# Own rows normalised on ScalarE, and residual and bias summed in memory by adding transfers

## The chip, the cores and the metric

The kernel runs on the eight cores of one Trainium2 chip. Every core runs the same program on its own part of the data. The metric is the device time of the slowest core in microseconds (us). In the rows PE is TensorE (PEld its weight loads), DVE is VectorE, ACT is ScalarE, POOL is GpSimd, SP is SyncE, which here only issues transfers. SPq, ACTq and POOLq are transfers issued by SP, ACT and POOL.

## The reference

The input x has 2 sequences of 8192 rows with 1024 columns. What is computed (weights and biases are inputs):

```
xn   = layernorm(x)                                   # per row, eps 1e-5
# first branch: linear attention and a gelu MLP
r    = rmsnorm(xn) ; q, k, v = r @ qkv_w.T            # 16 heads of 64
q, k = exp(-q*q/2), exp(-k*k/2)
out  = (q @ (k.T v)) / (q . sum(k) + 1e-6)            # per head, over the whole sequence
x1   = xn + gamma * (out @ proj_w.T + proj_b)
hd   = gelu(rmsnorm(x1) @ conv1_w.T + conv1_b)
a    = x1 + gamma * (hd @ conv2_w.T + conv2_b)
# second branch: three linear layers whose operands are rounded to fp4 in blocks of 16
f    = Q(silu(Q(xn) @ Q(w_gate).T) * (Q(xn) @ Q(w_up).T)) @ Q(w_down).T
y    = x + a + f
```

So the result is the sum of x, x1, gamma*(conv2 product), gamma*conv2_b and f. Below, "residual" is x, and "conv2 bias" is gamma*conv2_b.

## The kernel before

Four cores share a sequence. Each reads all 64 tiles of 128 rows of it (its own 16 tiles last) for k and v, and computes the output of its own 16 tiles (2048 rows) alone. The program is a list of **beats**; every engine walks through the same list in order and does its part of each beat, with semaphores between the engines. An engine that waits holds up all that stands behind it on that engine.

- 64 **kv** beats: load a tile, layernorm statistics on DVE, normalised bf16 copy on ACT, a transposing transfer issued by SP (xT), projection to k and v on PE, phi on ACT, and k.T v on PE. In the same beats the fp4 rounding of weights and own rows runs as **items**: DVE scales and rounds a 128x1024 tile, ACT takes magnitudes, POOL multiplies the scale back in (`out`) and stores it.
- **fin** and 8 **qn** beats: queries, and the first group of 512 own rows.
- 16 **proj** beats, one per own tile t. PE projects the attention output (`proj_half`, with one extra matmul per half for the bias row `gpb`). POOL normalises the own tile `xo` into `x1` (`x_norm`), DVE adds the product (`add_x1`), ACT takes the row norm (`row_rms`), DVE scales to `xn2` (`scale_xn2`), and ACT stores it (`xn2_store`, tensor xn2d). `xn2` has two buffers, so `row_rms` of tile t waits until the store of tile t-2 has landed. POOL then adds x1 and x (`x_sum`) and stores the sum to `oad`; the buffer of `xo` comes free when that store has landed. There are six `xo` buffers (four for the first ten tiles) and three `x1` buffers.
- 22 **unit** beats (gate and up products of the second branch), mixed with **conv1** and **conv2** beats. Ahead of conv1, ACT and POOL fold scales into the conv weights (`c1_fold`, `c2_fold`); SP loads these weights (`cw_load`, tile `cst`) into memory that the tiles of the proj beats used, and waits for those. A conv2 beat is two halves of 16 matmuls on PE, and after each one matmul of `ones1` with the row `gc2b`, which adds the conv2 bias. DVE adds the result to `oat`, loaded from `oad` by POOL and stored back there.
- **down** beats: the last product, added to `oad` and written to y.

At the very start POOL loads gamma and the two bias rows into one buffer `rowt`, one after the other, and multiplies each by gamma. `rowt` lies in the second of four `xT` buffers, and `xT_load` for tiles 4 to 7 waits until both products are done (`G_row`, 2).

## Time and profile before

| | us |
|---|---|
| runs of the kernel before | 1472.65, 1479.37, 1490.36 (median 1479.37) |
| the profiled execution, its own time | 1477.23 |
| its span on the slowest core (core 1) | 1475.3 |
| span of the other cores | 1464.7 to 1474.2 |
| mean granted TensorE clock, all cores | 0.972 to 0.977 of full speed |
| busy in the span: PE, DVE, ACT, POOL | 1342.7 (91%), 1054.7 (71%), 689.0 (47%), 543.6 (37%) |

A busy PE is not a PE at its peak, because matmuls overlap; how long a stretch of them takes is read from the start of one group to the start of the next. The share of an engine over the whole span mixes stages with different limits, so the stages are looked at one by one. In the time of core 1 the kv beats end at about 554 us, the proj beats of PE lie between 595 and 720, the units begin at 720, conv1 at 810, conv2 at 899, and down at 1315.

### The profile page before, as it was taken

The page shows a single profiled execution, that of the slowest core. Times are in us where ns is not written, and L with a number is a line of the kernel's source. Part 1 is how long each engine was busy: PE and PEld are TensorE (multiplying, and loading weights), DVE is VectorE, ACT ScalarE, POOL GpSimd, SP SyncE. Part 2 cuts the span into 40 slices and gives each one's busy share as a digit, 9 for nine tenths or more (in the row PEclk, how much of TensorE's full clock was granted, in tenths as well). Part 3 has the DMA queues.
Part 4 walks back from the last instruction along what each step waited for, and adds up shares of the span by engine and source line. Part 5 has one row for each costly group of instructions (what it writes and reads, how often), then busy time and mean ns, then how long its engine had stood idle before and what let it go on. Part 6 is the DMA issues. An engine that isn't in the chain of part 4 may idle for free.

```text
span 1475.3 us, 20701 instructions; the slowest of 8 cores (1464.7 to 1475.3 us)
## 1 busy us (share of the span) xinstructions
PE 1342.7 (91%) x6496; PEld 611.6 (41%) x6496; DVE 1054.7 (71%) x1256; ACT 689.0 (47%) x1017; POOL 543.6 (37%) x474
## 2 busy tenths in 40 slices
PE   2799999888899999888778879999999999999998
PEld 1344444433444444333233334444444456444443
DVE  3588888788999993798469999899798966111111
ACT  4477768555688867666272433235324522300000
POOL 3324343555433341467626563444343332100000
PEclk9999999999999999999989989999999999999999
DMA  9698889878654339589982635534434169895981
GB/s 280 202 241 216 253 241 189 235 205 205 194 140 132 85 97 250 132 211 236 237 274 90 155 107 135 153 93 108 108 115 121 51 118 190 175 190 138 185 176 72
DMA packets 273867, 248.39 MB, mean 168 GB/s; under 512 B 224848, under 2 KB 224864, under 8 KB 273760
## 3 DMA queue, kind: packets, MB, share of 16 engines
q1 hardware_dynamic: 234768, 113.85, 37.5%
q0 software_dynamic: 30928, 108.05, 23.0%
q10 hardware_dynamic: 8064, 25.17, 5.9%
q8 instruction: 54, 0.88, 0.3%
q14 instruction: 53, 0.43, 0.1%
HBM read 129.56 MB, written 64.49 MB: 132 GB/s over the span
## 4 chain that ended last, share of the span: by engine, by line
PE 44%; DVE 18%; DMA 15%; issue 12%; ACT 4%; POOL 3%; SPq 2%; DVEq 0%; ACTq 0%; POOLq 0%
PE ps L1470 15%; PE ps L1517 8%; PE ps L1499 8%; PE ps L1488 5%; DVE val L1034 5%; DMA val<-w_gate 4%; DVE scl L1019 4%; DMA xn2d<-xn 3%; PE ps L1317 3%; DMA val<-w_up 3%; PE ps L1350 2%; DVE scl L1022 2%; SPq L607 2%; DVE bnb L985 2%; POOL out L1186 2%
## 5 line engine op out<-in xcount | busy, mean ns | idle before, releaser
L1317 PE MATMUL ps<-w,xT 128*128 128x512 bf16 x2048 | 468.1, 386 | 42.6 <-ACT vext L790 21.9
L1186 POOL TENSOR_TENSOR out<-val,scl 128x1024 bf16<-128x1024 f32 x126 | 246.0, 1952 | 520.5 <-DVE val L1037 520.3
L1470 PE MATMUL ps<-rg,xqT 128*128 128x512 bf16 (+1 forms) x1536 | 316.4, 366 | 31.3 <-DVE val L1130 29.6
L1317 PEld LDWEIGHTS ps<-w,xT 128*128 128x128 bf16 x2048 | 199.3, 99 | 283.7 <-issue 69.1
L1470 PEld LDWEIGHTS ps<-rg,xqT 128*128 128x128 bf16 x1536 | 150.1, 99 | 193.2 <-issue 47.7
L1027 DVE TENSOR_TENSOR val<-val,inv 128x1024 f32<-128x1024 f32 x126 | 186.4, 1480 | 13.9 <-DVE inv L1025 0.9
L814 ACT ACTIVATE mag<-val 128x1024 f32<-128x1024 f32 x126 | 132.5, 1052 | 107.5 <-DVE val L1027 104.7
L1037 DVE SCALAR_TENSOR_TENSOR val<-mag,val 128x1024 f32<-128x1024 f32 x126 | 167.9, 1332 | 13.8 <-DVE val L1034 0.9
L1034 DVE SCALAR_TENSOR_TENSOR val<-mag,val 128x1024 f32<-128x1024 f32 x126 | 167.3, 1328 | 12.3 <-ACT mag L814 12.3
L1019 DVE TENSOR_REDUCE scl<-val 128x64 f32<-128x1024 f32 x126 | 152.0, 1206 | 29.0 <-DMA val<-w_gate 15.3
L1517 PE MATMUL ps<-wd,hqT 128*128 128x512 bf16 x704 | 154.0, 382 | 2.1 <-DMA hqT<-hqd 2.1
L739 ACT ACTIVATE xn<-xb,nall,rall 128x1024 bf16<-128x1024 f32 x64 | 79.2, 1241 | 108.8 <-DVE nall L1002 99.9
L936 ACT ACTIVATE val<-ps 128x512 f32<-128x512 f32 (+1 forms) x96 | 53.2, 560 | 159.6 <-PE ps L1470 152.4
L1488 PE MATMUL ps<-x2T,c 128*128 128x512 bf16 x512 | 116.1, 382 | 10.8 <-ACT hdT L956 10.8
L1499 PE MATMUL ps<-c,hdT 128*128 128x512 bf16 x512 | 115.9, 379 | 1.8 <-ACT hdT L956 0.9
L1144 DVE TENSOR_TENSOR yo<-ps,yo 128x512 f32<-128x512 f32 x32 | 22.1, 692 | 132.4 <-PE ps L1517 132.4
L1517 PEld LDWEIGHTS ps<-wd,hqT 128*128 128x128 bf16 x704 | 69.1, 98 | 86.7 <-issue 5.0
L985 DVE BATCH_NORM_STATS2 bnb<-xb 128x6 f32<-128x512 f32 x128 | 79.5, 680 | 35.5 <-DMA xb<-x_all 35.5
L790 ACT CAST vext<-ps 128x512 bf16<-128x512 f32 x128 | 73.4, 575 | 18.5 <-PE ps L1317 18.5
L1488 PEld LDWEIGHTS ps<-x2T,c 128*128 128x128 bf16 x512 | 49.4, 98 | 75.3 <-issue 19.0
L1025 DVE RECIPROCAL inv<-scl 128x64 f32<-128x64 f32 x126 | 69.7, 553 | 13.0
L1022 DVE TENSOR_SCALAR scl<-scl 128x64 f32<-128x64 f32 x126 | 69.3, 550 | 13.4
(91 smaller groups left out, 1227.2 us busy)
## 6 DMA issues: line engine op xcount, KB each, us to landing
xb<-x_all SPq DMA_DIRECT2D x64, 512.0 KB, 5.6
cst<-conv_wT SPq DMA_DIRECT2D x32, 512.0 KB, 7.0
val<-w_gate POOLq DMA_DIRECT2D x22, 512.0 KB, 6.0
val<-w_up POOLq DMA_DIRECT2D x22, 512.0 KB, 6.1
val<-w_down POOLq DMA_DIRECT2D x22, 512.0 KB, 5.1
hqd<-out POOLq DMA_DIRECT2D x44, 256.0 KB, 2.9
xo<-x_all SPq DMA_DIRECT2D x16, 512.0 KB, 6.3
oad<-xo POOLq DMA_DIRECT2D x16, 512.0 KB, 5.8
```

The lines of the kernel that those rows point to most:

```text
L814: engine.activation(mag[sl][:], val[sl][:], AF.Abs, scale=P22).then_inc(A_abs, 1)
L985: engine.bn_stats(bn[:, i * 12 + hf * 6:i * 12 + hf * 6 + 6], xb[n % 6][:, hf * 512:(hf + 1) * 512]).then_inc(V_bn, 1)
L1019: engine.tensor_reduce(scl[sl][:].unsqueeze(2), blk(val[sl][:]), AX.X, ALU.max, apply_absolute_value=True).then_inc(V_max, 1)
L1027: engine.tensor_tensor(blk(val[sl][:]), blk(val[sl][:]), inv[sl][:].unsqueeze(2).broadcast_to([128, 64, QB]), ALU.mult).then_inc(V_u, 1)
L1034: engine.scalar_tensor_tensor(val[sl][:], mag[sl][:], M22, val[sl][:], ALU.max, ALU.add).then_inc(V_t, 1)
L1037: engine.scalar_tensor_tensor(val[sl][:], mag[sl][:], M22, val[sl][:], ALU.max, ALU.subtract, reverse1=True).then_inc(V_r, 1)
L1186: engine.tensor_tensor(blk(out[sl][:]), blk(val[sl][:]), scl[sl][:].unsqueeze(2).broadcast_to([128, 64, QB]), ALU.mult).then_inc(G_out, 1)
L1317: mm = engine.matmul(bank[:], xt[:, kc, i * 128:(i + 1) * 128], wq_[part, kc][:, hh * 512:(hh + 1) * 512], start=kc == 0, stop=kc == 7)
L1470: mm = engine.matmul(bank[:, 0:w], xqT[kc][:, t * 128:(t + 1) * 128], ring[occ % 2][m][kc][:, 0:w], start=kc == 0, stop=kc == 7)
L1488: mm = engine.matmul(B[6 + m % 2][:], c1[kc][:, m * 128:(m + 1) * 128], x2T[kc][:], start=kc == 0, stop=kc == 7)
L1499: engine.matmul(B[6 + hh][:], hdT[m][:, i * 128:(i + 1) * 128], c2[m][:, hh * 512:(hh + 1) * 512], start=m == 0, stop=False)
L1517: mm = engine.matmul(B[2 * (t % 4) + hh][:], hqT[g % 2][kc][:, i * 128:(i + 1) * 128], wd[kc][hh][:], start=kc == 0, stop=kc == 21)
```

## The change

1. The two bias rows get a buffer each, outside the `xT` buffers. Both loads are issued together. `proj_b` times gamma goes to `gpb` as before; `conv2_b` times gamma stays in float32 and is written to a new row `c2r` in memory. `xT_load` no longer waits for `G_row`.
2. In kv beats 44 to 60 POOL issues, for each own tile, a copy of x from memory to `oad` (`own_copy`), and a beat later, when that copy has landed, an adding transfer of the row `c2r`, broadcast over 128 rows, onto it (`own_bias`).
3. In the proj beats ACT normalises the own tile in place (`own_x`: seven `xo` buffers, no `x1`). POOL's `x_norm` and `x_sum` are gone; `x_store` adds the tile x1 to `oad` by a transfer. `xo` loads are issued up to five beats ahead, and a buffer is reused when its adding store has landed.
4. What waited for POOL's sums (`G_xo`) now waits for the adding stores (`L_oa`): the loads of conv weights into `cst` 3 to 5, `oat` loads and gelu. `c1_fold` loses a wait.
5. conv2 has no bias matmul: 32 matmuls less on PE.

```diff
@@ xT_load (SP)
             elif n >= 8:
                 sp.wait_ge(V_wv, 8)
             else:
-                sp.wait_ge(G_row, 2)
                 sp.wait_ge(P_tr, 4)
@@ xo_load (SP)
-            k = xo_buf[t]
-            if xo_use[t] > 16:
-                sp.wait_ge(L_oa[k], xo_use[t] - 16)
+            k = t % 7
+            if t >= 7:
+                sp.wait_ge(L_oa[k], 16 * (t // 7))
+                sp.wait_ge(V_xn2, t - 6)
@@ cw_load (SP)
             else:
                 sp.wait_ge(V_xn2, T_own)
-                sp.wait_ge(G_xo, T_own)
+                for m in range(7):
+                    sp.wait_ge(L_oa[m], oa_all[m])
@@ scalar_program
+        def own_x(t):
+            ac.wait_ge(L_xo[t % 7], 16 * (t // 7 + 1))
+            ac.wait_ge(V_own, T_own // 2)
+            engine.activation(xo[t % 7][:], xo[t % 7][:], AF.Identity, bias=own_n[:, t:t + 1],
+                              scale=own_r[:, t:t + 1]).then_inc(A_own, 1)
@@ gpsimd_program
-        def x_norm(t):
...
-            engine.tensor_scalar(x1[t % 3][:], xk[:], own_r[:, t:t + 1],
-                                 own_n[:, t:t + 1], ALU.mult, ALU.add).then_inc(G_n, 1)
-
-        def x_sum(t):
...
-            engine.tensor_tensor(xo[k][:], x1[t % 3][:], xo[k][:], ALU.add
-                                 ).then_inc(G_xo, 1)
-            gp.wait_ge(G_xo, t + 1)
-            engine.dma_start(d_oa[t * 128:(t + 1) * 128, :], xo[k][:]
-                             ).then_inc(L_oa[k], 16)
+        def own_copy(t):
+            rows = slice(t * 128, (t + 1) * 128)
+            engine.dma_start(d_oa[rows, :], d_x[OG0 * 512 + t * 128:OG0 * 512 + (t + 1) * 128, :]
+                             ).then_inc(L_ox, 16)
+
+        def own_bias(t):
+            rows = slice(t * 128, (t + 1) * 128)
+            gp.wait_ge(L_ox, 16 * (t + 1))
+            gp.wait_ge(L_c2r, 16)
+            engine.dma_start(d_oa[rows, :], d_c2r.partition_broadcast(128), accum_op=ALU.add
+                             ).then_inc(L_oc, 16)
+
+        def x_store(t):
             gp.wait_ge(V_x1, 2 * t + 2)
+            gp.wait_ge(L_oc, 16 * T_own)
+            engine.dma_start(d_oa[t * 128:(t + 1) * 128, :], xo[t % 7][:], accum_op=ALU.add
+                             ).then_inc(L_oa[t % 7], 16)
@@ tensor_program, conv2
                     for m in range(16):
-                        engine.matmul(B[6 + hh][:], hdT[m][:, i * 128:(i + 1) * 128],
-                                      c2[m][:, hh * 512:(hh + 1) * 512], start=m == 0,
-                                      stop=False)
-                    engine.matmul(B[6 + hh][:], ones1[:], gc2b[:, hh * 512:(hh + 1) * 512],
-                                  start=False, stop=True).then_inc(P_c2, 1)
+                        mm = engine.matmul(B[6 + hh][:], hdT[m][:, i * 128:(i + 1) * 128],
+                                           c2[m][:, hh * 512:(hh + 1) * 512], start=m == 0,
+                                           stop=m == 15)
+                    mm.then_inc(P_c2, 1)
```

On POOL, in the kv beats of the first own tiles, the order was (rounded items: `out`, then its store):

```order
L1186 TENSOR_TENSOR out_76<-val_64,scl_82 128x1024 [waits v_r]
L1204 DMA wgq<-out_76 128x1024 [waits g_out]
L1186 TENSOR_TENSOR out_77<-val_65,scl_83 128x1024 [waits v_r]
L1204 DMA wuq<-out_77 128x1024 [waits g_out]
L1186 TENSOR_TENSOR out_78<-val_66,scl_84 128x1024 [waits v_r]
```

and is now:

```order
L1219 DMA oad<-x_all 16x8192
L1195 TENSOR_TENSOR out_76<-val_64,scl_82 128x1024 [waits v_r]
L1213 DMA wuq<-out_76 128x1024 [waits g_out]
L1226 DMA oad<-c2r 128x1024 [waits l_ox,l_c2r]
L1219 DMA oad<-x_all 16x8192
L1195 TENSOR_TENSOR out_77<-val_65,scl_83 128x1024 [waits v_r]
```

The copies and the adding transfers stand between the items, and the adding one waits for the copy before it, so the item behind it waits too.

On POOL, in three of the proj beats, the order was (lines 1218 and 1225 are `x_norm` and `x_sum`):

```order
L1186 TENSOR_TENSOR out_77<-val_65,scl_83 128x1024 [waits v_r]
L1204 DMA wdq<-out_77 128x1024 [waits g_out]
L1218 TENSOR_SCALAR x_0_218<-xo_209,own_r,own_n 128x1024 [waits l_xo3,v_xn2]
L1225 TENSOR_TENSOR xo_207<-x_1_219,xo_207 128x1024 [waits v_x1,g_n]
L1228 DMA oad<-xo_207 128x1024 [waits g_xo]
L1218 TENSOR_SCALAR x_1_219<-xo_206,own_r,own_n 128x1024 [waits l_xo0,v_xn2]
L1225 TENSOR_TENSOR xo_208<-x_2_220,xo_208 128x1024 [waits v_x1,g_n]
```

and is now:

```order
L1195 TENSOR_TENSOR out_76<-val_64,scl_82 128x1024 [waits v_r]
L1213 DMA wdq<-out_76 128x1024 [waits g_out]
L1189 DMA val_64<-w_down 128x1024
L1232 DMA oad<-xo_207 128x1024 [waits v_x1]
L1232 DMA oad<-xo_208 128x1024 [waits v_x1]
```

The two POOL passes over a tile are gone, and the adding store stands directly behind the items.

On ACT, in a proj beat with queries, the order was (line 841 is the row norm):

```order
L801 ACTIVATE qsq_212<-ps 128x512 [waits p_q,a_q]
L805 ACTIVATE phb_2_184<-qsq_212 128x512 [waits a_qsq]
L801 ACTIVATE qsq_213<-ps 128x512 [waits p_q,a_q]
L805 ACTIVATE phb_3_185<-qsq_213 128x512 [waits a_qsq]
L841 ACTIVATE xn_0_216,ssq<-x_0_218 128x1024 [waits v_x1,a_kphi]
```

and is now (line 836 is `own_x`, line 845 the row norm):

```order
L799 ACTIVATE qsq_213<-ps 128x512 [waits p_q,a_q]
L803 ACTIVATE phb_2_184<-qsq_213 128x512 [waits a_qsq]
L799 ACTIVATE qsq_214<-ps 128x512 [waits p_q,a_q]
L803 ACTIVATE phb_3_185<-qsq_214 128x512 [waits a_qsq]
L836 ACTIVATE xo_208<-xo_208,own_n,own_r 128x1024 [waits l_xo2]
L845 ACTIVATE xn_0_217,ssq<-xo_206 128x1024 [waits v_x1,a_kphi]
```

The normalisation stands ahead of the row norm of the tile two before it.

## Rows read from the trace of the kernel before

**Rows 1.** Page, shares of the span of the chain that ended last, by engine.

```profile
PE 44%; DVE 18%; DMA 15%; issue 12%; ACT 4%; POOL 3%; SPq 2%; DVEq 0%; ACTq 0%; POOLq 0%
```

**Rows 2.** Busy us by stretch: PE, PEld, DVE, ACT, POOL, then PE clock, DMA share, GB/s.

```profile
300.00:400.00 100.00, 84.04 (x428) 39.13 (x426) 89.00 (x103) 53.53 (x83) 51.19 (x48) 0.95 0.75 203
400.00:500.00 100.00, 95.52 (x514) 45.51 (x513) 93.85 (x132) 86.32 (x132) 32.07 (x26) 1.00 0.47 122
600.00:700.00 100.00, 90.47 (x373) 34.71 (x371) 86.10 (x92) 67.66 (x122) 62.17 (x46) 0.95 0.73 188
720.00:740.00 20.00, 11.28 (x51) 4.63 (x49) 9.99 (x11) 6.06 (x14) 7.96 (x7) 0.91 0.99 208
900.00:1000.00 100.00, 98.98 (x452) 43.10 (x450) 91.21 (x104) 29.85 (x38) 39.60 (x36) 1.00 0.49 129
```

**Rows 3.** Timeline, start: start us, us taken, engine, line, what; in brackets idle before.

```profile
51.34 1.24 ACT L739 ACTIVATE xn<-xb,nall,rall 128x1024 bf16<-128x1024 f32 x1
...
63.63 3.62 PE L1317 MATMUL ps<-w,xT 128*128 128x512 bf16 x16
...
67.36 2.33 POOL L1283 TENSOR_TENSOR gc2b<-rowt,gamsb 1x1024 bf16<-1x1024 f32 x1 [1.36 <-DMA rowt<-conv_b]
...
69.82 1.32 SPq L534 DMA_TRANSPOSE xT<-xn  x1
...
73.26 5.74 PE L1317 MATMUL ps<-w,xT 128*128 128x512 bf16 x16 [6.02 <-DMA xT<-xn]
```

**Rows 4.** Waits, 400 to 560 us: us in total, times, longest.

```profile
POOL out L1186 <- DVE val L1037: 82.7, 21, 5.7
```

**Rows 5.** Page, POOL's DMA queue; two of its transfers: KB each, median us to landing.

```profile
q0 software_dynamic: 30928, 108.05, 23.0%
...
oad<-xo POOLq DMA_DIRECT2D x16, 512.0 KB, 5.8
oat<-oad POOLq DMA_DIRECT2D x16, 512.0 KB, 5.1
```

**Rows 6.** Timeline of two proj beats, one DVE operation twice, POOL beside the first.

```profile
626.41 3.10 DVE L1022 TENSOR_SCALAR scl<-scl 128x64 f32<-128x64 f32 x1
...
627.11 2.34 POOL L1225 TENSOR_TENSOR xo<-x,xo 128x1024 f32<-128x1024 f32 x1
...
636.70 0.20 DVE L1022 TENSOR_SCALAR scl<-scl 128x64 f32<-128x64 f32 x1
```

**Rows 7.** Instruction groups: count | busy us, mean ns of one | idle before.

```profile
L1225 POOL TENSOR_TENSOR xo<-x,xo 128x1024 f32<-128x1024 f32 x16 | 39.5, 2468 | 0.0
...
L1218 POOL TENSOR_SCALAR x<-xo,own_r,own_n 128x1024 f32<-128x1024 f32 x16 | 21.5, 1348 | 0.7
...
L751 ACT ACTIVATE val<-xb,own_n,own_r 128x1024 f32<-128x1024 f32 x16 | 19.8, 1235 | 0.0
```

**Rows 8.** Chain of waits, 595 to 900 us: start us, us, what.

```profile
703.35 3.02 DMA xn2d<-xn
...
722.40 8.93 DMA xn2d<-xn
...
744.55 11.69 DMA cst<-conv_wT
```

**Rows 9.** Timeline, last own tile: POOL's sum, and SP's loads of conv weights.

```profile
740.49 2.35 POOL L1225 TENSOR_TENSOR xo<-x,xo 128x1024 f32<-128x1024 f32 x1
...
743.23 49.51 SPq L633 DMA_DIRECT2D cst<-conv_wT  x18
```

**Rows 10.** Chain of waits, one conv2 beat (L1499) and 64 matmuls of units (L1470).

```profile
899.58 3.45 PE ps L1499 x16
...
907.23 13.92 PE ps L1470 x64
921.15 3.45 PE ps L1499 x16
```

**Rows 11.** Timeline, PE, last conv2 beat.

```profile
1307.42 3.61 PE L1499 MATMUL ps<-c,hdT 128*128 128x512 bf16 x16 [0.87 <-DVE oat L1137]
```

More of the change, by code:

```diff
@@ L183, in build_nc @@
     d_y = nc.dram_tensor('y', [S_core, C], F32, kind='ExternalOutput').ap()
+    d_c2r = dtmp('c2r', [1, C], F32)
     d_xq = dtmp('xqd', [S_core, C], BF16)
@@ L268, in build_nc @@
     assert f == 32, f
-    xo_buf = [(t if t < 10 else t - 6) % 4 if t < 10 or t >= 12 else t - 6
-              for t in range(T_own)]
-    xo_use = [16 * xo_buf[:t + 1].count(xo_buf[t]) for t in range(T_own)]
-    xo_all = [16 * xo_buf.count(k) for k in range(6)]
     es = ExitStack()
@@ L438, in build_nc @@
                A0 + (156 * KB + 2080 * i if i < 2 else 20 * KB)) for i in range(3)]
-    rowt = at('rowt', [1, C], F32, A0 + 40 * KB)
+    rows = [at(f'rows{i}', [1, C], F32, A0 + (24 + 4 * i) * KB) for i in range(2)]
     ident = at('ident', [128, 128], BF16, A0 + 44 * KB)
@@ L451, in build_nc @@
     xn2 = [at(f'xn2_{i}', [128, C], BF16, A0 + (144 + 2 * i) * KB) for i in range(2)]
-    x1 = [at(f'x1_{i}', [128, C], F32, A0 + (148 + 4 * i) * KB) for i in range(3)]
     RG = (112, 64)
@@ L509, in build_nc @@
     n_pairs = n_unit_pairs
+    oa_all = [16 * len(range(k, T_own, 7)) for k in range(7)]
     NQ = 8 * NGO
@@ L660, in sync_program @@
             elif kind == 'qn':
+                if a == 0:
+                    for t in range(4, 7):
+                        xo_load(t)
                 xqT_load(a)
             elif kind == 'proj':
-                if 4 <= a + 2 < 10:
-                    xo_load(a + 2)
-                for t in {8: (10, 11), 9: (12, 13), 10: (14,), 11: (15,)}.get(a, ()):
-                    xo_load(t)
+                if 7 <= a + 5 < T_own:
+                    xo_load(a + 5)
                 if a < 4:
@@ L762, in c1_fold @@
             ac.wait_ge(P_pj, 2 * T_own)
-            for k in range(4, 6):
-                ac.wait_ge(L_oa[k], xo_all[k])
             ac.wait_ge(L_cw[fold_st[f]], 16 * fold_use[f])
@@ L840, in row_rms @@
                 ac.wait_ge(A_kphi, T_all)
-            engine.activation(xn2[t % 2][:], x1[t % 3][:], AF.Square,
+            engine.activation(xn2[t % 2][:], xo[t % 7][:], AF.Square,
                               accum_out=ssq[:, t:t + 1]).then_inc(A_sq, 1)
@@ L948, in scalar_program @@
                         ac.wait_ge(L_xn2[1], 16 * (T_own // 2))
-                        ac.wait_ge(G_xo, T_own)
+                        for k in range(7):
+                            ac.wait_ge(L_oa[k], oa_all[k])
                         e = fold_last[m // 4]
@@ L1051, in add_x1 @@
                 ve.wait_ge(P_pj, 2 * t + hh + 1)
-                ve.wait_ge(G_n, t + 1)
-                engine.tensor_tensor(x1[t % 3][:, cs], B[4 + hh][:], x1[t % 3][:, cs], ALU.add
+                ve.wait_ge(A_own, t + 1)
+                engine.tensor_tensor(xo[t % 7][:, cs], B[4 + hh][:], xo[t % 7][:, cs], ALU.add
                                      ).then_inc(V_x1, 1)
@@ L1057, in scale_xn2 @@
             ve.wait_ge(A_r2, t + 1)
-            engine.tensor_scalar(xn2[t % 2][:], x1[t % 3][:], ssq[:, t:t + 1], None, ALU.mult
+            engine.tensor_scalar(xn2[t % 2][:], xo[t % 7][:], ssq[:, t:t + 1], None, ALU.mult
                                  ).then_inc(V_xn2, 1)
@@ L1243, in oat_load @@
             else:
-                gp.wait_ge(G_xo, T_own)
+                for k in range(7):
+                    gp.wait_ge(L_oa[k], oa_all[k])
                 gp.wait_ge(V_xn2, T_own)
@@ L1276, in gpsimd_program @@
         engine.dma_start(gam[:], d_gamma.partition_broadcast(128)).then_inc(L_const[4], 16)
-        for n, (d_b, dst) in enumerate(((d_pb, gpb), (d_c2b, gc2b))):
-            if n:
-                gp.wait_ge(G_row, n)
-            engine.dma_start(rowt[:], d_b[:]).then_inc(L_row, 16)
-            gp.wait_ge(L_row, 16 * (n + 1))
-            gp.wait_ge(L_const[4], 16)
-            engine.tensor_tensor(dst[:], rowt[:], gam[0:1, :], ALU.mult).then_inc(G_row, 1)
-        for b, (kind, a) in enumerate(beats):
-            if kind == 'qn' and a == 6:
-                x_norm(0)
-            elif kind == 'proj':
-                if a + 1 < T_own:
-                    x_norm(a + 1)
-                if a >= 1:
-                    x_sum(a - 1)
+        for row, d_b in zip(rows, (d_pb, d_c2b)):
+            engine.dma_start(row[:], d_b[:]).then_inc(L_row, 16)
+        gp.wait_ge(L_row, 32)
+        gp.wait_ge(L_const[4], 16)
+        engine.tensor_tensor(gpb[:], rows[0][:], gam[0:1, :], ALU.mult).then_inc(G_row, 1)
+        engine.tensor_tensor(rows[1][:], rows[1][:], gam[0:1, :], ALU.mult).then_inc(G_row, 1)
+        gp.wait_ge(G_row, 2)
+        engine.dma_start(d_c2r[:], rows[1][:]).then_inc(L_c2r, 16)
+        for b, (kind, a) in enumerate(beats):
+            if kind == 'kv' and T_all - 20 <= a:
+                if 0 < a - (T_all - 20) <= T_own:
+                    own_bias(a - (T_all - 20) - 1)
+                if a - (T_all - 20) < T_own:
+                    own_copy(a - (T_all - 20))
+            elif kind == 'proj' and a >= 1:
+                x_store(a - 1)
             elif kind == 'unit' and a == first_unit:
-                x_sum(T_own - 1)
+                x_store(T_own - 1)
             elif kind == 'conv1' and a == (0, 3):
```

39 lines of the change are left out of this document (17 added, 22 removed).

## The prediction

> **What bounds the kernel now.** I read the chain of waits first, to see which engines end last: PE with 44% of the span, DVE 18%, DMA 15% [rows 1]. No single engine holds the whole program, so I read the busy time by stretches, which tells the limit of each stage [rows 2]. From 900 to 1000 us PE is busy 98.98 of 100 us at full clock: there a matmul less is time less. From 400 to 500 PE and DVE are both above 93%, and the DMA engines are busy 0.47 of the time. From 600 to 700, the proj beats, PE (90.47) and DVE (86.10) both have gaps. From 720 to 740 PE is busy 11.28 of 20, and the DMA share is 0.99. Last I read the timeline of the places that the change touches: the start [rows 3], a proj beat [rows 6], the end of the proj beats [rows 8, 9] and a conv2 beat [rows 10, 11]. In each the reader is to see what the waiting instruction waits for.
>
> The profiled execution took 1477.2 us, 2.1 below the median of the runs (1479.4). I sum against 1477.2.
>
> **The start.** ACT has the normalised tile 4 ready at 51.34 + 1.24 = 52.6 us, but SP issues its transposing transfer only at 69.82, after POOL's second bias product has ended at 67.36 + 2.33 = 69.7. PE, which had ended its last group at 67.25, stands still for 6.02 us, and its next 16 matmuls take 5.74 us where the same 16 took 3.62: after the idle time they run slower [rows 3]. The change removes the wait, and the transfer can go at 52.6, 14.6 us before PE needs it; it took 3.4 us (69.82 to 73.26). Gain 6.0 + 2.1 = 8.1. The stages behind are chained to this one by PE, but at 52 us other loads are in flight, so I take **-7**; bounds -8.1 and 0 (a stage behind that has its own limit takes all back).
>
> **Copies and bias sums in the kv beats.** An ordinary transfer of 512 KB on POOL's queue costs 23.0% of 1475.3 us over 108.05 MB, 3.14 us per MB, so 1.65 us of all 16 engines [rows 5]. No row shows an adding transfer. Its lower bound is 1.65 us, a plain store. As upper bound I take the time that a plain store takes to land, 5.8 us [rows 5], as if such transfers did not overlap. Nearest is what the kernel does with `oat`, a load and a store of the same bytes: 2 x 1.65 = 3.3 us, which I take. A kv beat has 40 matmuls, so 514 of them in 100 us [rows 2] make 7.8 us a beat, of which the DMA engines have 0.53, 4.1 us, free. Added are 1.65 + 3.3 = 4.95 us, 0.8 too much in a beat, 13 us over sixteen. The cover is depth: tile loads are issued some four beats ahead of the statistics that read them, and a rounded own tile has six slots. POOL's 32 issues and its wait for the copy lie in POOL's idle time (82.7 us of waiting for DVE between 400 and 560 [rows 4]). If the cover failed, the wait of `own_bias` would hold back the items behind it, then ACT's `own_norm`, then PE. I take **0**; bounds 0 and +13.
>
> The Trainium skill, "Collectives: The Full Stack", Part 3, says that an add inside the DMA path reads two sources for each write and so ran at half the rate of a copy (1.93 measured). By it an adding store costs 3.2 us, an estimate from that page, and the sum below stays as it is; with the price of a plain store it would be 1461. No run here shows it yet.
>
> **POOL's passes in the proj beats.** 16 x 1.348 + 16 x 2.468 = 61 us of POOL go [rows 7]. POOL itself is not on the path, but DVE is: its 64-column `tensor_scalar` takes 3.10 us at 626.41, until POOL's pass ends at 629.45, and 0.20 at 636.70, where POOL does not run [rows 6]. Two such rows of 3.1 us lie on the chain, so 5.8 us; POOL's item passes, which stay, may meet some of these instructions instead. **-5**; bounds -9 and 0.
>
> **ScalarE's pass.** 16 x 1.235 = 19.8 us, priced by the same operation on the same shape [rows 7]. In beats 8 to 15 it fits into ACT's waits for the store of xn2 (3.02 us and more [rows 8]). In beats 0 to 7 ACT also does the queries, and what stands behind it is the row norm, then DVE's `scale_xn2`. The upper bound is 8 x 1.235 = 9.9, the lower 0; I take two beats, **+2.5**.
>
> **Adding stores in the proj beats.** From the later proj beats on the chain goes from store to row norm to store of `xn2`; such a store lands in 3.02 us at 703 and in 8.93 at 722 [rows 8], where the DMA engines are at 0.99 [rows 2]. With 3.3 for 1.65, the eight stores of beats 8 to 15 add 8 x 1.65 = 13 us of DMA work there. One xn2 store waits for part of one adding store, and three `xo` loads come a beat or more earlier than now, so I take **+5**; bounds 0 and 8 x 4.15 = +33.
>
> **Conv weights.** SP issues the loads of `cst` 2 to 5 at 743.23, released when POOL's last sum (740.49 + 2.35 = 742.84) and the last xn2 store are done [rows 9]; their landing, 11.69 us, is on the chain [rows 8]. Now `cst` 3 to 5 wait until the last adding store has landed. It can issue where the sum began, at 740.5, and lands 5.8 later or more, at 746.3: **+3**, bounds 0 and +6. Queued behind are ACT's folds, then its magnitudes for DVE.
>
> **The bias matmuls.** A conv2 beat goes from 899.58 to 907.23, 7.65 us; the next 64 matmuls without such a row take 13.92, so 32 take 6.96 [rows 10]. 0.69 x 16 = 11.0 us, in a stage that PE fills. In the last four beats PE already waits 0.87 us for DVE's add to `oat` [rows 11], whose store and load back set a pace, so a part returns: **-10**; bounds -11 and -8.
>
> Sum: -7 + 0 - 5 + 2.5 + 5 + 3 - 10 = -11.5, so 1465.7; I forecast **1466**.
>
> **Rivals.**
>
> *B, adding transfers are dear.* At 5.8 us each, the eight late stores put 33 us in place of 5 into the saturated stretch, and the conv weights wait 6 in place of 3: 1466 + 28 + 3 = **1497**, slower. It decides from the point where the late stores cost 11.5 us more than forecast, 16.5 in all, 2.1 us per store above a plain one, 3.7 us each. For it: the DMA share of 0.99 [rows 2] and landing times that triple there [rows 8]. Against it: twice the bytes explain only 3.3.
>
> *C, they cost what plain ones do,* and ACT's pass is hidden: -7 - 5 + 3 - 10 = -19, **1458**. For it: the bytes that cross into memory are the same.
>
> *D, the head start is lost.* From 300 to 400 PE is busy only 84 of 100 us, with the DMA share at 0.75 [rows 2]; if that stage runs at the pace of weight loads of its own, 7 us return: **1473**. Against it: those loads are issued by the same beats, which all move forward.
>
> **How the numbers follow.** A change of 1% (14.8 us around 1479) is about what a measurement of this kernel can tell. Forecast 0.42, B 0.30, C 0.18, D 0.10. The forecast's own range, 1456 to 1476, lies half below 1464.6: 0.21 faster, 0.21 the same. C is faster (0.18), D the same (0.09, 0.01 faster), B slower (0.25) or, with a price between, the same (0.05). Faster 0.40, same 0.35, slower 0.25. The range goes from 1450 (C with each term at its better bound: -8.1 - 9 + 0 - 11 = -28, 1449) to 1500 (B and a little of the kv bound).
>
> **What would show it.** At the start PE's idle time of 6.02 before tile 4 is gone, and the kv beats end some 7 us earlier; if only the first holds, D. The landing time of `oad<-c2r` and `oad<-xo`, and the packet time of POOL's queue, give the price of adding: 3.3 or less for the forecast, above 3.7 for B, with longer waits of ACT for xn2d and of SP for `oad`. DVE's 3.1 us rows in the proj beats are gone. A conv2 beat takes 6.96 and the stretch from the first conv2 beat to down is 10 us shorter. The forecast is wrong if POOL stands at `own_bias` so long that the items of the kv beats fall behind, or if SP's wait for `oad` holds back the `xo` loads until ACT waits for them.

## The result, and the profile after

The changed kernel takes 1571.8 us (median of 1555.9 to 1604.1) beside 1483.6 us (1472.7 to 1490.4) for the kernel before on the same chip: ratio 1.057, 95% interval 1.045 to 1.069. It is slower, and 72 us above the upper end of the predicted range (1450 to 1500). The ratios here leave out runs in which one die showed a lower granted clock or that lay over 1.5% above the fastest, of the changed kernel the one of 1604.1, and the traces of e6_rows and e9_write, which are of such runs, are not in the table below. The profiled execution took 1555.9 us, with a span of 1554.3 on its slowest core, 0; the other cores' spans go down to 1512.8, where those of before lie between 1464.7 and 1475.3.

Where the time went is seen best by stage. The table has, for each trace, the end of the last kv matmul, and the lengths from there to the last matmul of the projection, from there to the first of down, and of down; each is the median over the eight cores. The kernels below the second line are the experiments of the next section.

| us | kv ends | fin, qn, proj | units to conv2 | down |
|---|---|---|---|---|
| before | 557.6 | 163.4 | 589.5 | 158.1 |
| after | 586.9 | 203.3 | 579.9 | 158.5 |
| e1_start | 544.9 | 162.8 | 591.0 | 157.4 |
| e3_no_sum | 540.9 | 179.2 | 583.7 | 157.0 |
| e7_no_sum_plain | 544.6 | 167.0 | 581.7 | 156.8 |
| e12_order | 543.1 | 163.9 | 577.9 | 158.3 |
| e2_lag | 618.2 | 187.7 | 581.9 | 157.1 |
| e5_spread | 578.5 | 185.4 | 586.4 | 158.3 |
| e10_write_lag | 582.4 | 178.3 | 584.5 | 157.0 |
| e11_short | 593.5 | 211.8 | 581.5 | 156.1 |
| e13_price | 545.3 | 162.2 | 641.3 | 160.2 |
| e15_half | 555.3 | 187.7 | 581.2 | 156.8 |
| e14_late | 542.4 | 182.2 | 625.0 | 157.4 |
| c1_down | 544.5 | 162.5 | 584.4 | 156.7 |
| c2_down2 | 543.4 | 162.0 | 580.7 | 184.4 |

Against before, the kv beats end 29 us late, the stage of fin, qn and proj is 40 longer, units to conv2 is 10 shorter. The page's chain of waits, by engine, answers to [rows 1]; DMA has gone from 15% to 26%:

```profile
PE 39%; DMA 26%; DVE 12%; issue 9%; SPq 7%; POOL 3%; ACT 3%; DVEq 0%; ACTq 0%; POOLq 0%
```

The busy time by stretch (columns as in [rows 2]):

```profile
400.00:500.00 100.00, 84.78 (x442) 39.28 (x441) 93.44 (x118) 72.70 (x113) 31.51 (x34) 0.97 0.94 176
500.00:600.00 100.00, 75.93 (x372) 35.16 (x371) 42.54 (x52) 48.18 (x69) 33.59 (x36) 0.90 0.79 157
600.00:700.00 100.00, 61.82 (x263) 24.64 (x261) 46.82 (x55) 56.45 (x93) 25.11 (x24) 0.84 1.14 146
700.00:800.00 100.00, 66.11 (x250) 23.93 (x251) 48.45 (x66) 53.80 (x91) 25.00 (x23) 0.81 1.12 204
...
1000.00:1100.00 100.00, 97.67 (x451) 43.77 (x450) 89.39 (x101) 36.40 (x45) 39.41 (x36) 1.00 0.45 119
```

From 400 to 500 us the DMA share is 0.94, where it was 0.47; from 600 to 800 it is above 1 (the times of packets overlap), and no engine is busy for even 70 of 100 us. After that PE is the limit again.

POOL's queue and its transfers on the page and in the view of the DMA queues (columns as in [rows 5]):

```profile
q0 software_dynamic: 33776, 124.83, 31.1%
...
oad<-x_all POOLq DMA_DIRECT2D x16, 512.0 KB, 11.4
oad<-c2r POOLq DMA_DIRECT2D x16, 512.0 KB, 10.3
xo<-x_all SPq DMA_DIRECT2D x16, 512.0 KB, 20.5
oad<-xo POOLq DMA_DIRECT2D x16, 512.0 KB, 11.7
```

A plain store of an own tile landed in 5.8 us before; the adding one takes 11.7, the bias sum 10.3, the copy queued behind a sum 11.4. What that does to POOL, in its timeline and in the waits (us in total, times, longest):

```profile
452.48 0.87 POOL L1226 DMA_DIRECT2D oad<-c2r  x1 [8.69 <-DMA oad<-x_all]
453.05 0.81 POOL L1219 DMA_DIRECT2D oad<-x_all  x1
453.58 2.25 POOL L1195 TENSOR_TENSOR out<-val,scl 128x1024 bf16<-128x1024 f32 x1
...
466.08 0.87 POOL L1226 DMA_DIRECT2D oad<-c2r  x1 [9.08 <-DMA oad<-x_all]
```

```profile
POOL oad L1226 <- DMA oad<-x_all: 129.3, 15, 14.9
...
DVE xn L1067 <- ACT ssq L851: 91.4, 14, 31.6
...
ACT xn L845 <- DMA xn2d<-xn: 75.3, 10, 30.0
```

On POOL a beat now takes 13.6 us (452.48 to 466.08; the fifteen distances between its sums have that mean too), not 7.8, with 9 us of standing at each sum. PE runs ahead of it: its kv beats 44 to 60 take 167 us in this core, 9.8 each, where they took 129. The last rounded own tile is stored late, and so SP starts the transposing loads of these tiles at 623.65 (560.33 in core 1 before), and needs 77.57 us for the eight (34.34):

```profile
623.65 77.57 SPq L572 DMA_TRANSPOSE xqT<-xqd  x8
```

So they run beside the proj beats, and ACT waits up to 30.0 us for a store of xn2 that landed in 3 to 9 us before [rows 8]. Four more rows, of the timeline at the start, of DVE's 64-column operation in the proj beats (ns least, median, most), and of the chain in conv2:

```profile
53.56 6.39 SPq L530 DMA_TRANSPOSE xT<-xn  x1
...
62.20 7.07 PE L1323 MATMUL ps<-w,xT 128*128 128x512 bf16 x32
```

```profile
L1031 DVE TENSOR_SCALAR scl<-scl x5: 195/196/197, 657.3 to 740.4; 128x64 f32<-128x64 f32 x5
```

```profile
989.37 6.91 PE ps L1505 x32
```

The transfer of tile 4 goes at 53.56, not 69.82, and PE has no idle time in front of its next groups [rows 3]. DVE's rows of 3.10 us are gone [rows 6]. A conv2 beat takes 6.91, not 7.65 [rows 10].

### The profile page after: what moved, and what is told of

Read it like the earlier page. It is cut to its first block, busy times and chain, and to the rows that moved or that the text cites. A ratio compares the mean times of both kernels' runs of the same rounds, so it can differ in the third digit from the quotient of the medians.

```text
span 1554.3 us, 20642 instructions; the slowest of 8 cores (1512.8 to 1554.3 us)
## 1 busy us (share of the span) xinstructions
PE 1338.0 (86%) x6464; PEld 613.3 (39%) x6464; DVE 1046.1 (67%) x1256; ACT 709.6 (46%) x1033; POOL 510.4 (33%) x475
## 4 chain that ended last, share of the span: by engine, by line
PE 39%; DMA 26%; DVE 12%; issue 9%; SPq 7%; POOL 3%; ACT 3%; DVEq 0%; ACTq 0%; POOLq 0%
PE ps L1476 14%; DMA oad<-x_all 12%; PE ps L1522 10%; PE ps L1505 6%; PE ps L1323 5%; SPq L572 5%; DMA val<-w_gate 5%; PE ps L1494 5%; DMA xn2d<-xn 4%; DVE val L1043 4%; DVE scl L1028 2%; POOL out L1195 2%; SPq L561 1%; DVE val L1046 1%; DVE inv L1034 1%
## 5 line engine op out<-in xcount | busy, mean ns | idle before, releaser
L1195 POOL TENSOR_TENSOR out<-val,scl 128x1024 bf16<-128x1024 f32 x126 | 251.1, 1993 | 468.4 <-DVE val L1046 468.0
L1036 DVE TENSOR_TENSOR val<-val,inv 128x1024 f32<-128x1024 f32 x126 | 190.0, 1508 | 13.9 <-DVE inv L1034 0.9
L1046 DVE SCALAR_TENSOR_TENSOR val<-mag,val 128x1024 f32<-128x1024 f32 x126 | 174.5, 1385 | 13.8 <-DVE val L1043 0.9
L1043 DVE SCALAR_TENSOR_TENSOR val<-mag,val 128x1024 f32<-128x1024 f32 x126 | 168.5, 1337 | 16.0 <-ACT mag L812 15.9
L1398 PE MATMUL ps<-pj,phb 128*128 128x512 bf16 x256 | 66.7, 408 | 29.3 <-DVE xo L1062 29.3
L773 ACT ACTIVATE ksq<-ps 128x512 f32<-128x512 f32 x128 | 70.4, 586 | 17.0 <-PE ps L1323 16.9
## 6 DMA issues: line engine op xcount, KB each, us to landing
oad<-x_all POOLq DMA_DIRECT2D x16, 512.0 KB, 11.4
oad<-c2r POOLq DMA_DIRECT2D x16, 512.0 KB, 10.3
```

The source lines that it names most:

```text
L1036: engine.tensor_tensor(blk(val[sl][:]), blk(val[sl][:]), inv[sl][:].unsqueeze(2).broadcast_to([128, 64, QB]), ALU.mult).then_inc(V_u, 1)
L1043: engine.scalar_tensor_tensor(val[sl][:], mag[sl][:], M22, val[sl][:], ALU.max, ALU.add).then_inc(V_t, 1)
L1046: engine.scalar_tensor_tensor(val[sl][:], mag[sl][:], M22, val[sl][:], ALU.max, ALU.subtract, reverse1=True).then_inc(V_r, 1)
L1195: engine.tensor_tensor(blk(out[sl][:]), blk(val[sl][:]), scl[sl][:].unsqueeze(2).broadcast_to([128, 64, QB]), ALU.mult).then_inc(G_out, 1)
```

## The experiments

The theories: **W**, POOL's wait for a landing paces the kv beats; **T**, it is the DMA work of the transfers; later **R** (the packets of a sum all read one row), **D** (the add itself), **P** (the copies' long packets hold up the short ones) and **X** (transposing loads and adds stretch each other). Each reading begins with the ratio to the kernel before and its 95% interval.

### e1_start: the start alone, on the kernel before

```diff
-                sp.wait_ge(G_row, 2)
                 sp.wait_ge(P_tr, 4)
...
+        for row, d_b in zip(rows, (d_pb, d_c2b)):
+            engine.dma_start(row[:], d_b[:]).then_inc(L_row, 16)
```

> The kernel before with one part of the change: the two bias rows are loaded at once, and the transposing load of tiles 4 to 7 no longer waits for POOL's products. The forecast's term says -7 us (bounds -8.1 and 0). Rival, from the trace of the changed kernel, in which core 1 ends its 48th kv tile 18 us earlier than before and core 0 10 us earlier: the head start grows on the way, -10 to -18. Rival D: lost behind, 0.

Ratio 0.993 (0.991 to 0.996), 10 us less; kv ends 12.7 us earlier and the gain stays to the end. The interval, -6 to -14 us, holds the forecast's -7 and the 8.1 that I could see at the start; whether the head start grows on the way is not shown. Rival D falls.

### e2_lag: each sum four beats behind its copy

```diff
-                if 0 < a - (T_all - 20) <= T_own:
-                    own_bias(a - (T_all - 20) - 1)
+                if 4 <= a - (T_all - 20):
+                    own_bias(a - (T_all - 20) - 4)
```

> The changed kernel, with each bias sum put four beats behind its copy in place of one, so that POOL finds the copy landed; the same transfers, the same bytes. Theory W (POOL's wait for a landing, 8 to 9 us in each of 15 beats, holds back the items, so that the own tiles' stores come 64 us late and the transposing loads run into the proj beats): the kv loss of about 40 us and most of the proj loss of 20 to 60 us go, and the time is 1450 to 1485, ratio to before 0.98 to 1.00. Theory T (the transfers' own DMA time, 5.4 us more in a beat that has 4.1 us free, and POOL's queue behind them): little comes back, ratio 1.03 to 1.06.

1.067 (1.059 to 1.076): no better than the change itself, so W falls as the cause of the loss. The view of the DMA queues and the waits (420 to 620 us, core 1) show what takes the wait's place, and SP's timeline how far it goes:

```profile
oad<-x_all POOLq DMA_DIRECT2D x16, 512.0 KB, 28.7
oad<-c2r POOLq DMA_DIRECT2D x16, 512.0 KB, 31.0
```

```profile
DVE bnb L994 <- DMA xb<-x_all: 56.9, 3, 30.5
...
POOL oad L1226 <- DMA oad<-x_all: 6.1, 1, 6.1
```

```profile
470.31 40.43 SPq L530 DMA_TRANSPOSE xT<-xn  x1
```

POOL hardly waits, and its queue fills: a sum lands after 31.0 us. SP stands 40.43 us at the issue of one transposing load, which takes 1.2 when undisturbed, and DVE waits 56.9 us for tiles (`xb`), whose loads SP issues behind it. With its wait POOL had only kept that queue short.

### e3_no_sum: copies and adding stores, no sums

```diff
-                if 0 < a - (T_all - 20) <= T_own:
-                    own_bias(a - (T_all - 20) - 1)
...
-            gp.wait_ge(L_oc, 16 * T_own)
+            gp.wait_ge(L_ox, 16 * T_own)
```

> The changed kernel without the sum of the bias row in memory (left out: the second convolution's bias in the result); the copies and the adding stores stay, and POOL waits for nothing in the kv beats. Theory W: ratio 0.98 to 1.00, the same as with the lag. Theory T: of the 5.4 us that a beat has too much, 3.9 are the sum and go, so the kv beats are nearly free again, but the adding stores of the proj beats stay: 1.00 to 1.03. The two theories differ here in whether this kernel is equal to the one with the lag (W) or clearly faster (T).

1.0035 (1.0003 to 1.0067). The sums cost 0.053 x 1483 = 79 us, and kv ends no later than in e1_start, which has no copies. POOL's queue and the copies on the page (core 0):

```profile
q0 software_dynamic: 31472, 116.44, 26.7%
...
oad<-x_all POOLq DMA_DIRECT2D x16, 512.0 KB, 6.6
```

The queue's time is 0.267 x 1475.3 = 393.9 us against 0.311 x 1554.3 = 483.4 after: with each sum it grows by **5.6 us of all 16 DMA engines** (4.8 by the medians of the eight cores, 393.8 and 470.5), not by the 3.3 of the forecast. That is not the price of a sum by itself, as it holds what the sums stretch: in kv beats 44 to 60 even the 256-byte packets of the transposing loads, on another queue, take 34 ns with the sums and 23 without (means of eight cores). A copy behind no sum lands in 6.6.

### e5_spread: the sums in every second kv beat from 33 on

```diff
+            if kind == 'kv' and a >= 31 and a % 2:
+                if a >= 33:
+                    own_bias((a - 33) // 2)
+                if a < 63:
+                    own_copy((a - 31) // 2)
```

> The changed kernel with copies and bias sums spread over kv beats 31 to 63, one of each in every second beat, the sum two beats behind its copy; the same transfers. Theory W: POOL's wait is gone, ratio 0.98 to 1.00, equal to the kernel with the lag. Theory T: half the DMA work in a beat (2.7 us in 4.1 free), so the kv loss goes too, while with the lag it stays: ratio 0.98 to 1.01, and 0.03 or more below the one with the lag.

1.032 (1.024 to 1.041). Better than the lag, as T has it, but well above the 1.01 that T allowed: spreading returns less than half, and kv still ends 38 us later than without sums.

### e6_rows: every packet of a sum reads a row of its own

```diff
+                engine.dma_start(d_c2w[:, 0:C], d_c2r.partition_broadcast(128)).then_inc(L_c2w, 16)
...
-            engine.dma_start(d_oa[rows, :], d_c2r.partition_broadcast(128), accum_op=ALU.add
+            engine.dma_start(d_oa[rows, :], d_c2w[:, 0:C], accum_op=ALU.add
```

> The changed kernel, with the bias row laid out 128 times in memory first (once, by one transfer in kv beat 40, a row every 8 KB), so that each of the 128 packets of a sum reads a row of its own; the same bytes and packets, the same waits. Theory R (the packets of a sum all read the same 4 KB, and stand in each other's way): the sums' packets fall from a mean of some 600 ns to the 330 to 390 that adding stores from xo have, the sums cost some 30 us in place of 79, ratio 1.01 to 1.03. Theory D (an add whose source lies in memory too is this dear): nothing changes, 1.05 to 1.06.

1.044 (1.037 to 1.051, from two runs), between what R and D expected; the interval meets that of the change. If the shared row has a part, it is the smaller one.

### e9_write: the row written, not added

```diff
-            engine.dma_start(d_oa[rows, :], d_c2r.partition_broadcast(128), accum_op=ALU.add
+            engine.dma_start(d_oa[rows, :], d_c2r.partition_broadcast(128)
```

> The changed kernel, with the bias row written over the own rows in place of added (left out: the residual in the result); the same 128 reads of one row, 512 KB written, nothing read back. Theory R (the shared source row): the packets stay long, well above 300 ns, and most of the 79 us stay, ratio 1.03 to 1.05. Theory D (the add): packets near the plain 160 to 200 ns, ratio 1.00 to 1.02.

1.032 (1.024 to 1.041, from two runs): without the read of the sum, about half of the 0.053 is left. So the add is about half of the cost in time, and D alone does not explain the rest.

### e10_write_lag: the written row, four beats behind its copy

```diff
-                if 0 < a - (T_all - 20) <= T_own:
-                    own_bias(a - (T_all - 20) - 1)
+                if 4 <= a - (T_all - 20):
+                    own_bias(a - (T_all - 20) - 4)
```

> The kernel with the written bias row (1.0324), and each of these writes four beats behind its copy in place of one (left out: the residual). Theory W (POOL's wait for a landing paces the kv beats wherever the DMA engines are not full): a write costs 160 ns a packet without disturbance, 1.3 us, so copy, write and the beat's own 4.1 us make about 7 of 7.7 us; without the wait the 86 to 107 us of POOL's waiting go and the kv beats run at their own pace: ratio 1.00 to 1.01. Theory T (DMA work alone): a lag returns nothing, as with the adds, 1.03.

1.037 (1.031 to 1.043, from two runs), as without the lag, and the written row lands after 21.3 us (core 1):

```profile
oad<-c2r POOLq DMA_DIRECT2D x16, 512.0 KB, 21.3
```

Again nothing comes back without the wait. But the transfers were not of half the work: POOL's queue takes 460.1 us here and 393.8 without sums (medians of eight cores), 4.1 us for each write where a sum has 4.8, and not the 1.3 that I had counted. So the work of a beat did not fit here either, and W where it fits stays untested.

### e11_short: the copies without 32 KB packets, on e2_lag

```diff
+            for cs in (slice(0, 512), slice(512, C)):
+                engine.dma_start(d_oa[rows, cs],
```

> The kernel with the sums four beats behind their copies (1.0671), each copy as two transfers of 2 KB rows in place of 16 packets of 32 KB; the same bytes. Theory P (packets of the queues take turns on a DMA engine, so each 256-byte packet of a transposing load waits out one packet of POOL's queue as long as that has a backlog; a copy's 32 KB packet takes 1.2 to 2.5 us): SP no longer stands 40 us at one transposing load, the stall of the kv beats shrinks by half or more, ratio 1.02 to 1.04. Theory T (the sum of DMA time alone, 8.3 us of packets in a beat of 7.7): nothing changes, 1.06 to 1.07.

1.069 (1.057 to 1.081, from two runs): the time is unchanged, so P as the main cause falls. The stages are not: kv ends at 593.5 in place of 618.2, a third of the loss against e3, and the stage behind takes 211.8 in place of 187.7. In core 1 SP still stands 28.18 and then 25.41 us at two transposing loads, with packets of 4 KB in the copies. The cores of both traces lie wide apart (575 to 613 and 592 to 629), so a part of the long packets in the kv loss is neither shown nor excluded.

### e13_price: the transfers by themselves

Sixty added transfers into memory that nothing reads, six forms by turns:

```diff
+            if v in (1, 2, 4):
+                engine.dma_start(to, {1: row, 2: wide, 4: gam[:]}[v], accum_op=ALU.add
+                                 ).then_inc(L_scr[v], 16)
+            else:
+                engine.dma_start(to, {0: row, 3: wide, 5: gam[:]}[v]).then_inc(L_scr[v], 16)
```

> The kernel before with the changed start, and 60 transfers of 512 KB into a memory area that nothing reads, one in each unit, conv1 and conv2 beat from the eleventh on, where PE sets the pace: by turns a written broadcast row, an added broadcast row, an add from separate rows, a copy from separate rows, an add from SBUF, a plain store from SBUF. It prices each by itself. Theory D: the adds take twice what the plain ones take, wherever they read. Theory R: both forms that read one row are dearer than those that read separate rows. Theory X: alone an add takes some 330 ns a packet and lands in 5 to 7 us, and only beside transposing loads do both grow, to 500 ns and more for the adds and to 50 ns and more for the 256-byte packets (18 alone), while plain stores beside them stay below 220.

Medians, over the transfers of all eight cores, of the time from issue to landing, where no packet of a transposing load ran meanwhile, and where 1000 or more did (16 to 49 transfers in each field; other transfers ran beside both):

| 512 KB | no transposing | beside transposing |
|---|---|---|
| one row, written | 6.8 us | 8.8 us |
| separate rows, copied | 8.5 | 12.2 |
| SBUF, stored | 5.7 | 10.4 |
| one row, added | 9.1 | 13.3 |
| separate rows, added | 10.2 | 13.0 |
| SBUF, added | 10.7 | 11.3 |

Without transposing loads beside them the adds take 1.2 (separate rows), 1.3 (one row) and 1.9 (SBUF) times as long as the plain ones, so D's twice holds from SBUF alone. One row is not slower than many: R falls. Plain stores beside transposing loads are stretched as well, so X as I had it (adds alone) falls; what a transfer costs depends on what else the queues carry. The sixty transfers lengthened units to conv2 by 50 us, 641.3 for e1_start's 591.0, so they were not free where PE sets the pace either.

### e14_late: the same sums in the unit and conv beats

```diff
+            if 0 <= b - first_beat_unit - 2 < T_own:
+                own_bias(b - first_beat_unit - 2)
```

> The changed kernel with the sixteen bias sums moved from the kv beats to the unit, conv1 and conv2 beats, one a beat from the third unit beat on, after each tile's adding store; the same transfers and bytes, all computed. If a sum costs the time that it costs only because the kv beats have no DMA time to spare (4 of 7.7 us are used, and the tile's statistics wait for loads), the sums cost nothing here: ratio 1.00 to 1.01, that of the kernel without them (1.0035). If a sum costs some 5 us wherever it stands: 1.05.

1.030 (1.024 to 1.036), neither: 39 us for the sums, all in the stage that holds them (625.0 for 583.7). Busy time by stretch, in core 1, of this kernel and then of the one without sums, where it does the same work:

```profile
880.00:920.00 40.00, 27.77 (x117) 11.99 (x118) 22.20 (x19) 12.80 (x16) 27.91 (x23) 0.80 0.78 119
920.00:960.00 40.00, 18.61 (x80) 7.88 (x79) 26.22 (x31) 6.28 (x8) 9.80 (x7) 0.79 0.97 151
```

```profile
874.00:914.00 40.00, 39.46 (x183) 17.73 (x182) 36.83 (x44) 13.85 (x17) 17.45 (x16) 1.00 0.48 128
```

With the sums the DMA share is 0.78 to 0.97 for 0.48, at about the same GB/s, and the granted clock averages 0.80 for 1.00, as PE is busy for 46.4 of 80 us. What POOL waits for on the way are the conv weights (core 1, from the units on, first with the sums, then without):

```profile
POOL c L1243 <- DMA cst<-conv_wT: 42.4, 6, 21.3
```

```profile
POOL c L1240 <- DMA cst<-conv_wT: 9.6, 2, 7.1
```

In the eight cores POOL stands 34 to 51 us ahead of these folds, without the sums 8 to 12; the longest landing of `cst` is 30.3 us for 11.1. POOL hardly waits at the sums themselves (0.2 us). So it is loads on SP's queue that come late beside the sums. Place matters too: these sixteen sums cost the stage 2.6 us each, e13's sixty transfers, from the eleventh beat on, 0.8 each, with POOL 9 to 12 us ahead of the folds.

### e15_half: half the bytes of each sum

```diff
+            rows = slice(t * 128, t * 128 + 64)
+            engine.dma_start(d_oa[rows, :], d_c2r.partition_broadcast(64), accum_op=ALU.add
```

> The changed kernel with each sum over 64 of its 128 rows (left out: the second bias of the other rows). If the loss begins where a beat's DMA work passes the beat (8.2 us with the whole sum, 6.9 with half of it, against 7.7), it is gone: 1.00 to 1.015. If it goes with the bytes, half of it stays: 1.025 to 1.035.

1.012 (1.006 to 1.017): the first half costs 0.008, the second 0.045. The loss grows faster than the work, as it must where it begins only when a beat is full, and that range came out. But kv ends 14 us later than without sums already (with whole ones 46), so half a sum does not quite fit; and as half the rows are half the packets, bytes and packets are not told apart.

### e7_no_sum_plain and e12_order: the proj beats

e7 is e3 with plain stores; e12 is e7 with ScalarE's pass behind the row norm:

```diff
-            engine.dma_start(d_oa[t * 128:(t + 1) * 128, :], xo[t % 7][:], accum_op=ALU.add
+            engine.dma_start(d_oa[t * 128:(t + 1) * 128, :], xo[t % 7][:]
```

```diff
+                if a >= 1:
+                    row_rms(a - 1)
                 if a + 1 < T_own:
                     own_x(a + 1)
-                if a >= 1:
-                    row_rms(a - 1)
```

> The changed kernel without the bias sums and with plain stores in the proj beats (left out: residual and second bias in the result). Against the kernel without the sums alone (1.0035) it prices the add in the proj beats: where the adds are the cause that the proj stage took 174 to 184 us there in place of 160 to 163 before, it comes back to 160 or less and the ratio is 0.985 to 0.993; where ScalarE's pass or the earlier xo loads are, the stage stays above 170 and the ratio is 1.00. By the forecast's terms the adds are 5 us and the pass 2.5.

> The kernel without sums and with plain stores (0.986; left out: residual and second bias), ScalarE's pass over the next own tile put behind the row norm in place of ahead of it. There DVE was 21 us less busy in the proj beats than in the kernel before and the stage was still 5 us longer, with DVE waiting 31 us for the row norm in place of 9. If ScalarE's pass on the way to the row norm is what takes the gain, the stage falls by 5 to 15 us, ratio 0.975 to 0.983. If it is the store of xn2 that the norm waits for, nothing changes, 0.986.

e7: 0.986 (0.981 to 0.991). So the adds in the stores cost 0.0175, 26 us with some 9 on either side; in the stage's median it is 179.2 for 167.0. The queue's time is 0.254 x 1465.8 = 372.3 against 393.9, 1.35 us more for an adding store (1.64 by the medians of the eight cores, 367.5 and 393.8):

```profile
q0 software_dynamic: 31472, 116.44, 25.4%
```

The stage is 4 us longer than in e1_start, which still has POOL's passes. DVE's wait for the row norm, in e1_start and then in e7 (proj beats of core 1):

```profile
DVE xn L1057 <- ACT ssq L846: 9.3, 6, 3.3
```

```profile
DVE xn L1067 <- ACT ssq L851: 30.6, 11, 5.6
```

The time that DVE gains, it waits for ScalarE, in every core: there the wait is 8 to 23 us in e1_start and 31 to 39 in e7. e12: 0.988 (0.981 to 0.996), the stage 3 us shorter, the time the same within the intervals. The order was a small part.

### c1_down and c2_down2: two kernels that compute all

c1 is e1_start without the bias matmuls; POOL adds the bias row to the tile that each down beat loads back:

```diff
+            if kind == 'down':
+                gp.wait_ge(L_gc, 16)
+                gp.wait_ge(L_yo[a % 4], 16 * (a // 4 + 1))
+                engine.tensor_tensor(yo[a % 4][:], yo[a % 4][:], gam[:], ALU.add
+                                     ).then_inc(G_y, 1)
```

> The kernel before with the changed start, no bias matmuls in conv2, and the bias row added by POOL to the tile that each down beat loads back (one pass of 2.4 us on the idle POOL, from a broadcast row that takes the place of gamma once that is used up); the proj beats as before. The start measured -10, the matmuls should be -11, the passes 0: ratio 0.984 to 0.989. If DVE or the load of the tile becomes late by POOL's pass, the down stage, 156 us before, grows and the gain is the start's alone, 0.993.

**0.989 (0.983 to 0.995), faster than both kernels.** POOL's sixteen passes of 2.35 us and DVE's sums on the page, with their idle time:

```profile
L1318 POOL TENSOR_TENSOR yo<-yo,gamsb 128x1024 f32<-128x1024 f32 x16 | 37.5, 2350 | 92.7 <-DMA yo<-oad 92.7
...
L1146 DVE TENSOR_TENSOR yo<-ps,yo 128x512 f32<-128x512 f32 x32 | 22.1, 692 | 129.9 <-PE ps L1528 125.7 <-POOL yo L1318 4.1
```

DVE waits 125.7 us for PE and 4.1 for POOL: the passes are hidden. c2 is e12 with residual and bias in the down beats: x is loaded into `yo`, POOL adds the bias row, and an adding load brings the tile of `oad` on top:

```diff
+            engine.tensor_tensor(yo[t % 4][:], yo[t % 4][:], gam[:], ALU.add).then_inc(G_y, 1)
...
+            engine.dma_start(yo[t % 4][:], d_oa[t * 128:(t + 1) * 128, :], accum_op=ALU.add
+                             ).then_inc(L_ya[t % 4], 16)
```

> All computed, without copies and sums in the kv beats and with plain stores in the proj beats: residual and bias are summed in the down beats, where x is loaded again, POOL adds the bias row, and an adding transfer brings the tile from memory; ScalarE's pass stands behind the row norm. If the order of ScalarE's work is worth 5 to 15 us, this is 0.975 to 0.983 and the fastest; without that 0.986 to 0.99, as the kernel with the bias in the down beats (0.9889). If the adding transfers come late in the down beats (some 10 us each, a beat is 9.6), the down stage grows from 153 and the ratio is above 0.99.

1.014 (1.005 to 1.022): down takes 184.4 for 157. In core 1 PE waits once for a transposing load, and DVE for the adding loads:

```profile
PE ps L1520 <- DMA hqT<-hqd: 38.8, 1, 38.8
DVE yo L1153 <- DMA yo<-oad: 36.3, 4, 11.6
```

In the eight cores these are 10.0 to 47.7 and 12.5 to 103.9 us. So the adding loads come late, as the rival had it, and a transposing load beside them too; which of the two takes the 27 us is not told apart.

## Why the prediction was wrong, by its own steps

**The bias sums in the kv beats: the step that failed.** It had the right comparison, the work added to a beat against the 4.1 us that the DMA engines had free, and named the wait of `own_bias` as what would prove it wrong. But it went on with the middle price of a sum, 3.3, alone, and so bounded the term by +13; its own upper price, 5.8, went only into rival B's stores. Measured is a growth of 5.6 us of all engines for a sum (4.8 by the medians). With that and a copy at 1.65 the same working gives 1.65 + 5.6 = 7.25 us against 4.1 free, 3.15 too much in a beat and 50 over sixteen (38 with 4.8); kv ended 46 later than without sums. The 4.1 are what was free, the beat's own work is 0.47 x 7.8 = 3.7; the expectation of e10, which adds 4.1 as the own work, has it the wrong way round. POOL did stand at `own_bias`, 129.3 us in all, as the prediction's sign of being wrong had it, but that wait is not the cause: without it nothing came back (e2). The cover by depth (tiles loaded four beats ahead, six slots) did not hold a debt that grows with every beat. And the debt is not paid there: the stage behind, which the step took as untouched, grew by 24 us, as the late own tiles put SP's transposing loads beside the proj beats. By the median of the cores' spans the sums cost 66 us (1528.5 for 1463.0), and 79 in the slowest core (1554.3 for 1475.3).

**The copies: right.** kv ends at 540.9 with them and at 544.9 without.

**The start: right.** -10 (-6 to -14) for -7; the mechanism shows in SP's row at 53.56, and PE's idle time there, 4.6 to 6.3 us in each core before, is gone in all eight (no wait over 1.5 us is left).

**POOL's passes and ScalarE's pass: the sign of the sum was wrong.** Forecast -5 + 2.5. DVE's 3.1 us rows went, as forecast, but the proj stage became 4 us longer (e7 against e1). What was late next is ScalarE's row norm: DVE's wait for it grew by some 20 us, where I had priced two beats, 2.5. How much of it is ScalarE's pass is open, as moving the pass behind the norm (e12) gave 3 us of the stage back.

**The adding stores: the price right, the term too small.** An adding store takes 1.35 us of all engines more than a plain one, forecast 1.65. The Trainium skill, "Collectives: The Full Stack", Part 3, has an add in the DMA path at half the rate of a copy. The traces agree for these stores, where 1.65 + 1.35 is 1.8 times the plain price. They do not for adds whose source lies in memory, which landed 1.2 to 1.3 times as late as plain transfers (e13). The cost in time was +26 by the ratios and +12 by the stage's median, forecast +5, bounds 0 and +33: more than part of one store is waited for. (The two traced runs, 1476.9 and 1467.4 us, lie only 9.5 us apart, so the stage shows less.)

**The conv weights: not told apart.** ACT stands 10 to 14 us ahead of its folds in the eight cores, 5 to 8 before, which fits the +3. But units to conv2 got 10 us shorter with both this wait and the missing matmuls in it, and in the kernels with both it is 577.9 to 583.7, no longer than in c1_down, which has the old wait (584.4).

**The bias matmuls: right for the beat, near it for the stage.** A beat takes 6.91. From the first conv2 matmul to the first of down it is 8.9 us less in c1_down against e1_start, where only these matmuls go (416.0 to 407.1), and 6.2 after against before (414.6 to 408.4); forecast -10, bounds -11 and -8.

**The rivals.** B had the direction but the wrong place: dear were the sums, not the stores, and its 1497 is 75 below the time. C and D fell, by the price and by e1_start.

The parts: -10 (start), 0 (copies), 79 (sums), 26 (adding stores) and -11 (matmuls, 0.69 x 16) make +84, and 0.057 x 1483 is 84. The 79 and the 26 are differences in one row of kernels (after, e3, e7), so what this checks is the rest, e7's -21 us (-28 to -13): the start and the matmuls explain it, and nothing is left for POOL's and ScalarE's passes and the conv weights, within some 10 us.

**What stays open.** Why transfers within memory take so much of the engines beside the work of a kv beat (4.8 us for a sum, 4.1 for a write, by the queue's growth) is not settled. It is not POOL's wait alone (e2, e10); the one source row and the copies' long packets are a part at most. The add is about half of the cost in time, though a write keeps the queue nearly as busy. Copies, sums and writes all went by POOL's queue; another queue was not tried for the copies and writes.

## What to carry to other kernels

Where work is added to a paced loop, carry both ends of its price through every term: here, once it passed the beat's spare time, the debt grew with each beat, and half the bytes cost 12 us where the whole cost 79. DMA time that shows as free at a share of 0.5 was worth less than it looked, as the transfers that were there and the new ones slowed each other (34 ns for 23 in the packets of the transposing loads). A sum done by an engine that is idle in a later stage, on a tile that is loaded there anyway, cost nothing here, where the same sum by DMA cost 79 us.

## What the runs showed of the hardware

- While POOL's queue had a backlog (its sums landed after 31.0 us), SP stood 40.43 us at the issue of one transposing load that takes 1.2 otherwise.
- With no transposing load beside them, adding transfers of 512 KB landed in 9.1 to 10.7 us where plain ones took 5.7 to 8.5, from SBUF as from memory; reading one row 128 times was not slower than reading 128 rows.
- Sixteen copies of 512 KB within memory, each in 16 packets of 32 KB, cost the kv beats nothing; sixteen sums of the same bytes cost them 46 us.
- Where sums ran beside them, loads on SP's queue landed late: those of the conv weights after up to 30.3 us, 11.1 at most without the sums.
